# A block-binarised SwiGLU layer on one core: one more weight pair computed with seven products, staged differences on GpSimd

**Trace summary.** One profiled execution on the slowest core, in us unless ns is written; L12 is line 12 of the kernel. 1 busy time (PEld: TensorE's weight loads), 2 busy tenths in 40 slices (PEclk: granted clock), 3 DMA queues, 4 the chain that ended last, 5 costly groups with the idle time before them and its releaser, 6 DMA issues.

```text
span 239.6 us, 2917 instructions
## 1 busy us (share of the span) xinstructions
PE 235.9 (98%) x1084; PEld 197.5 (82%) x1084; DVE 176.8 (74%) x213; ACT 135.5 (57%) x189; POOL 1.2 (0%) x5
## 2 busy tenths in 40 slices
PE   8999999999999999999999999999999999999995
PEld 8998888888887888888888888888888888888884
DVE  4988989996989679799999994887863452523054
ACT  5499989797999789985475541631513131322000
POOL 1000000000000000000000000000000000000000
PEclk9999999999999999999999999999999999999999
DMA  6999902485389945734622202110220760000045
GB/s 187 409 410 408 375 12 42 168 304 189 92 308 307 347 156 191 229 101 200 210 71 75 89 10 80 20 68 0 88 90 0 196 242 0 3 0 0 0 164 186
DMA packets 12509, 36.09 MB, mean 151 GB/s; under 512 B 1360, under 2 KB 2384, under 8 KB 12496
## 3 DMA queue, kind: packets, MB, share of 16 engines
q1 hardware_dynamic: 12352, 35.92, 42.8%
q10 hardware_dynamic: 144, 0.00, 0.0%
HBM read 33.82 MB, written 2.10 MB: 150 GB/s over the span
## 4 chain that ended last, share of the span: by engine, by line
PE 98%; DVE 1%; issue 0%; DVEq 0%
PE psum L473 15%; PE psum L475 15%; PE psum L477 15%; PE psum L569 10%; PE psum L568 10%; PE psum L570 10%; PE psum L368 3%; PE psum L362 3%; PE psum L433 2%; PE psum L410 2%; PE psum L434 2%; PE psum L411 2%; PE psum L396 2%; PE psum L395 2%; PE psum L455 2%; PE psum L454 2%
## 5 line engine op out<-in xcount | busy, mean ns | idle before, releaser
L569 PE MATMUL psum<-w_low,y_high 128*128 128x512 f32 (+1 forms) x114 | 43.9, 385 | 0.0
L570 PE MATMUL psum<-w_high,y_low 128*128 128x512 f32 (+1 forms) x114 | 43.9, 385 | 0.0
L568 PE MATMUL psum<-w_high,y_high 128*128 128x512 f32 (+1 forms) x114 | 43.9, 385 | 0.0
L1065 DVE TENSOR_TENSOR y_low<-hidden,y_high 128x1024 fp32r<-128x1024 f32 x14 | 17.0, 1223 | 25.5 <-ACT y_high L771 25.3
L771 ACT CAST y_high<-hidden 128x1024 fp32r<-128x1024 f32 x14 | 14.7, 1054 | 35.0 <-PE psum L570 35.0
L473 PE MATMUL psum<-y_high,w_high 128*128 128x512 f32 x88 | 34.4, 391 | 0.0
L475 PE MATMUL psum<-y_low,w_high 128*128 128x512 f32 x88 | 34.3, 390 | 0.0
L477 PE MATMUL psum<-y_high,w_low 128*128 128x512 f32 x88 | 34.2, 389 | 0.0
L473 PE MATMUL psum<-y_high,plain_w_high 128*128 128x512 f32 x66 | 25.8, 391 | 0.0
L475 PE MATMUL psum<-y_low,plain_w_high 128*128 128x512 f32 x66 | 25.7, 389 | 0.0
L477 PE MATMUL psum<-y_high,plain_w_low 128*128 128x512 f32 x66 | 25.7, 389 | 0.0
(11 more groups left out here) (108 smaller groups left out, 406.5 us busy)
## 6 DMA issues: line engine op xcount, KB each, us to landing
ring<-in_m SPq DMA_DIRECT2D x34, 512.0 KB, 4.6
ring<-in_w SPq DMA_DIRECT2D x9, 512.0 KB, 3.8
hidden<-in_w SPq DMA_DIRECT2D x6, 512.0 KB, 12.4
scratch<-in_w SPq DMA_DIRECT2D x5, 512.0 KB, 4.3
hidden<-in_x SPq DMA_DIRECT2D x4, 512.0 KB, 5.8
scratch<-in_x SPq DMA_DIRECT2D x1, 2048.0 KB, 10.1
out<-scratch SPq DMA_DIRECT2D x7, 256.0 KB, 2.0
hidden<-in_cond_w SPq DMA_DIRECT2D x2, 128.0 KB, 2.2
```

The lines of the kernel that those rows point to most:

```text
L568: nc.tensor.matmul(dst, h_high, w_high[:, w_set, m], start=start, stop=False, skip_group_check=part)
L569: nc.tensor.matmul(dst, h_high, w_low[:, w_set, m], start=False, stop=False, skip_group_check=part)
L570: return nc.tensor.matmul(dst, h_low, w_high[:, w_set, m], start=False, stop=stop, skip_group_check=part)
L1065: nc.vector.tensor_tensor(h_part(y_low, u), hidden_of(u).rearrange("p (h t) -> p h t", h=2), h_part(y_high, u).bitcast(F32), ALU.subtract)\
```

**Old kernel.**

| | us |
|---|---|
| time, median of 3 runs | 241.85 (241.63 to 242.14) |
| the profiled execution's own time | 241.41 |
| its span | 239.6 |
| TensorE busy | 235.9 (98%) |
| VectorE busy | 176.8 (74%) |
| ScalarE busy | 135.5 (57%) |
| GpSimd busy | 1.2 (0%) |

**Task.**

```python
def _binary_diff_weight(w, base):
    d = w - base
    coeff = jnp.mean(jnp.abs(d))
    return base + coeff * jnp.sign(d)

y = jnp.einsum('bct,bcd->bdt', x, weights[condition])      # x: 32 x 32 x 512
W1, W3 = ...(w1, mean_w1), ...(w3, mean_w3)                # 1792 x 512 each
W2 = ...(w2, mean_w2)                                      # 512 x 1792
gate = jnp.einsum('bsh,ih->bsi', y2, W1)                   # y2: y's 1024 rows of 512
up = jnp.einsum('bsh,ih->bsi', y2, W3)
out = x + jnp.einsum('bsi,hi->bsh', jax.nn.silu(gate) * up, W2)
```

**Change tried.** Pair 2 of gate moves from CLASSIC to SEVEN, so pair 1 alone is computed with eight products and twelve pairs have seven. The differences of all fourteen staged pairs move from VectorE's list to GpSimd, which makes them in order as their loads land. The absolute sums of staged pairs 2 to 6 move from ScalarE to VectorE (a reduction with absolute values); those of 0, 1 and 7 to 13 stay on ScalarE, and one semaphore becomes two. The lists of TensorE, ScalarE and VectorE beside pairs 1 to 3 are written anew, the staged pairs are taken at other steps (ABSORBED), the mean of up's absolute sums moves behind p5 of pair 6, and the loads of staged pairs 1 and 2 wait for other steps. Blank lines are left out of the diff.

```diff
@@ -42,7 +42,7 @@
-    CLASSIC = [1, 2]
+    CLASSIC = [1]
     SEVEN = [q for q in range(1, 2 * PAIRS) if q not in CLASSIC]
@@ -57,7 +57,10 @@
     BLOCKS = 14
-    ABSORBED = ({4: 4, 5: 6, 6: 7, 7: 8, 8: 10, 9: 11, 10: 12, 11: 13}, {4: 5, 7: 9})
+    ABSORBED = ({3: 1, 4: 3, 5: 5, 6: 7, 7: 8, 8: 10, 9: 11, 10: 12, 11: 13}, {3: 2, 4: 4, 5: 6, 7: 9})
+
+
+    ABS_ACT = [0, 1] + list(range(PAIRS, 2 * PAIRS))
     W1_CHUNKS = [(u * UNIT, PAIR) for u in range(0, TILES - 2, 2)] + [
         ((TILES - 2) * UNIT, UNIT),
@@ -176,7 +179,8 @@
         w1_abs_dve = sem("w1_abs_dve")
         diff_ready = sem("diff_ready")
         sign_done = sem("sign_done")
-        abs_done = sem("abs_done")
+        abs_act = sem("abs_act")
+        abs_dve = sem("abs_dve")
         mean_summed = sem("mean_summed")
         coeff_ready = sem("coeff_ready")
@@ -215,6 +219,16 @@
         group_done = sem("group_done")
         result_ready = sem("result_ready")
+        def act_abs(r):
+
+            return sum(i <= r for i in ABS_ACT)
+
+        def abs_summed(engine, r):
+
+            engine.wait_ge(abs_act, act_abs(r))
+            if r + 1 > act_abs(r):
+                engine.wait_ge(abs_dve, r + 1 - act_abs(r))
+
         def chunk(c):
             first, columns = W1_CHUNKS[c]
             return slice(first, first + columns)
@@ -306,12 +320,13 @@
                     sp.wait_ge(t_added, 1)
                 elif r == 1:
                     sp.wait_ge(plain_low_ready, 1)
+                    sp.wait_ge(sums_ready, 3)
                 elif r == 2:
                     sp.wait_ge(plain_low_ready, 2)
-                    sp.wait_ge(sums_ready, 3)
+                    sp.wait_ge(sums_ready, 6)
                 else:
                     sp.wait_ge(sign_done, r - 2)
-                    sp.wait_ge(abs_done, r - 2)
+                    abs_summed(sp, r - 3)
                 sp.dma_start(stage_w[r % 3], w[:, pair]).then_inc(staged_w[r % 3], 16)
                 if r == 0:
                     sp.wait_ge(early_low_ready, 2)
@@ -339,7 +354,7 @@
                 staged(PAIRS + i)
             for q in range(2 * PAIRS, 3 * PAIRS):
                 reload(q)
-            sp.wait_ge(abs_done, 2 * PAIRS)
+            abs_summed(sp, 2 * PAIRS - 1)
             sp.wait_ge(up_drained, PAIRS)
             sp.dma_start(result, x_dram).then_inc(residual_in, 16)
             out_dram = out.rearrange("(g b) c t -> (b c) g t", g=GROUPS)
@@ -353,7 +368,16 @@
         @block.gpsimd
         def _(pool):
+            def absorb(r):
+
+                pool.wait_ge(staged_w[r % 3], 16 * (r // 3 + 1))
+                pool.wait_ge(staged_m[r % 2], 16 * (r // 2 + 1))
+                nc.gpsimd.tensor_tensor(stage_w[r % 3], stage_w[r % 3], stage_m[r % 2], ALU.subtract)\
+                  .then_inc(diff_ready, 1)
+
             nc.gpsimd.memset(mix_diag, 0.0).then_inc(diag_zeroed, 1)
+            for r in range(2 * PAIRS):
+                absorb(r)
         @block.tensor
         def _(pe):
@@ -376,7 +400,7 @@
                     pe.wait_ge(w1_abs_act, ACT_SUMS)
                     bank = psum[:, MEAN_BANK, 0:parts]
                 else:
-                    pe.wait_ge(abs_done, phase * PAIRS)
+                    abs_summed(pe, phase * PAIRS - 1)
                     i = len(SEVEN) if phase == down else nth(phase * PAIRS)
                     if i - 3 < GATE_SEVEN:
                         pe.wait_ge(gate_drained, i - 2)
@@ -385,17 +409,6 @@
                     bank = psum[:, AB_BANKS[i % 3], 0:parts]
                 nc.tensor.matmul(bank, mean_of[:], abs_sum[:, phase, 0:parts], start=True, stop=True)\
                   .then_inc(mean_summed, 1)
-
-            def whole(dst, w_set, column, half):
-
-                for k in range(KT):
-                    n = slice(column + k * P, column + (k + 1) * P)
-                    b = half * KT + k
-                    nc.tensor.matmul(dst, w_high[:, w_set, n], y_high[:, b, :], start=(k == 0), stop=False)
-                    nc.tensor.matmul(dst, w_high[:, w_set, n], y_low[:, b, :], start=False, stop=False)
-                    last = nc.tensor.matmul(dst, w_low[:, w_set, n], y_high[:, b, :], start=False,
-                                            stop=(k == KT - 1))
-                return last
             def early_base(u):
@@ -435,35 +448,24 @@
                                                 stop=(k == KT - 1))
                     last.then_inc(early_sign_summed, 1)
-            def first_pair():
-
-                for t in range(2):
+            def first_pair(t, half):
+
+                if half == 0:
                     if t == 0:
                         pe.wait_ge(early_base_read, 4)
                     else:
                         pe.wait_ge(first_low_ready, 3)
                         pe.wait_ge(early_gate_ready, 1)
-                    for half in range(2):
-                        dst = psum[:, STEP_BANKS[t] + half, :]
-                        for k in range(KT):
-                            if t == 0 and half == 0 and k % 2 == 0:
-                                pe.wait_ge(first_low_ready, k // 2 + 1)
-                            n = slice(t * UNIT + k * P, t * UNIT + (k + 1) * P)
-                            b = half * KT + k
-                            nc.tensor.matmul(dst, w_high[:, 1, n], y_high[:, b, :], start=(k == 0), stop=False)
-                            nc.tensor.matmul(dst, w_high[:, 1, n], y_low[:, b, :], start=False, stop=False)
-                            last = nc.tensor.matmul(dst, w_low[:, 1, n], y_high[:, b, :], start=False,
-                                                    stop=(k == KT - 1))
-                        last.then_inc(classic_summed, 1)
-
-            def classic(q, group):
-
-                t, half = group // 2, group % 2
-                if group == 0:
-                    pe.wait_ge(plain_low_ready, q - 1)
-                if half == 0:
-                    pe.wait_ge(classic_drained, 2 * CLASSIC.index(q) - 1 + t)
-                whole(psum[:, STEP_BANKS[t] + half, :], q % 2, t * UNIT, half).then_inc(classic_summed, 1)
+                dst = psum[:, STEP_BANKS[t] + half, :]
+                for k in range(KT):
+                    if t == 0 and half == 0 and k % 2 == 0:
+                        pe.wait_ge(first_low_ready, k // 2 + 1)
+                    n = slice(t * UNIT + k * P, t * UNIT + (k + 1) * P)
+                    b = half * KT + k
+                    nc.tensor.matmul(dst, w_high[:, 1, n], y_high[:, b, :], start=(k == 0), stop=False)
+                    nc.tensor.matmul(dst, w_high[:, 1, n], y_low[:, b, :], start=False, stop=False)
+                    last = nc.tensor.matmul(dst, w_low[:, 1, n], y_high[:, b, :], start=False, stop=(k == KT - 1))
+                last.then_inc(classic_summed, 1)
             def product(dst, high, low, part, b, start):
@@ -538,11 +540,10 @@
             def first_step(q):
+                first_pair(1, 0)
                 p1(q)
-                classic(q - 1, 1)
+                first_pair(1, 1)
                 p5(q)
-                classic(q - 1, 2)
-                classic(q - 1, 3)
                 p6(q)
                 p3(q)
@@ -550,9 +551,11 @@
                 p1(q)
                 p7(q - 1)
-                if q in (PAIRS - 1, 2 * PAIRS - 1):
-                    mean(q // PAIRS + 1, PAIRS)
+                if q == 2 * PAIRS - 1:
+                    mean(down, PAIRS)
                 p5(q)
+                if q == PAIRS - 1:
+                    mean(up, PAIRS)
                 p2(q - 1)
                 p6(q)
                 p4(q - 1)
@@ -620,8 +623,8 @@
             early_sign(0)
             early_base(1)
             early_sign(1)
-            first_pair()
-            classic(2, 0)
+            first_pair(0, 0)
+            first_pair(0, 1)
             first_step(SEVEN[0])
             for q in SEVEN[1:]:
                 step(q)
@@ -702,16 +705,14 @@
                   .then_inc(sign_done, 1)
             def abs_of_diff(r):
-                nc.scalar.activation(stage_w[r % 3], stage_w[r % 3], ACT.Abs,
-                                     accum_out=abs_sum[:, 1 + r // PAIRS, r % PAIRS:r % PAIRS + 1])\
-                  .then_inc(abs_done, 1)
+                phase, i = 1 + r // PAIRS, r % PAIRS
+                nc.scalar.activation(stage_w[r % 3], stage_w[r % 3], ACT.Abs, accum_out=abs_sum[:, phase, i:i + 1])\
+                  .then_inc(abs_act, 1)
             def plain_high(q):
                 act.wait_ge(full_ready, q - 1)
-                if q == 2 or q == SEVEN[0]:
+                if q == SEVEN[0]:
                     act.wait_ge(early_sign_summed, 4)
-                elif q in CLASSIC:
-                    act.wait_ge(classic_summed, 4 * CLASSIC.index(q) - 4)
                 elif q in SEVEN:
                     if nth(q) >= 3:
                         act.wait_ge(p4_summed, nth(q) - 2)
@@ -724,14 +725,16 @@
             def sums_high(q):
```

(134 more changed lines are left out.)

**Forecast.** TensorE, busy 98% of the span, was taken as the bound: 241.85 us less 1.36 us for six matmuls gives 240.5, and 0.2 us allowed for waits gives 240.7 us, range 240.2 to 243.0.

**After the run.** Change in run time: +3.8%.

The changed kernel takes 251.01 us (median of 4, 250.1 to 251.55) against 241.74 us (241.22 to 242.14) for the kernel before beside it: ratio 1.038, 95% interval 1.0355 to 1.0405. It is 3.8% slower, 9.3 us. The profiled execution took 250.77 us, its span is 249.0 us. Ratios leave out an execution more than 1.5% above its kernel's fastest; that is one in this document, the 250.59 us of the run gpsimd_alone.

What follows compares the result with a forecast made beforehand.

Steps and rivals of the forecast that it cites:

- What TensorE saves: Pair 2 on TensorE: 42 matmuls instead of 48, six fewer at 0.227 us each, 1.36 us off the path.
- The slack of the new lists: VectorE and ScalarE lists: pair 2's and pair 3's combinations ready about 0.8 us before TensorE asks; 0.2 us allowed for waits.
- the price of turn-taking: GpSimd and VectorE alternating SBUF reads: VectorE pushed up to 1.6 us past its slack, about 242.8 us; chance 0.35.
- The length of a subtraction: On GpSimd, reading two operands: perhaps twice a VectorE one, 2.4 us.
- The count: Subtractions on GpSimd that push VectorE past its slack: three, between 30 and 56 us.

Runs made afterwards that it cites:

- gpsimd_alone: The kernel before with only the fourteen subtractions moved from VectorE to GpSimd, pair 2 keeping eight products: 248.59 us, ratio 1.0271 to the kernel before.

**Why the prediction was wrong.**

The forecast was faster, 240.7 us in a range of 240.2 to 243.0; the kernel takes 251.01 us, 9.3 us more than the 241.74 us of the kernel before.

- **The main cause.** GpSimd's fourteen subtractions read two operands in SBUF, the on-chip memory. A VectorE instruction with two operands in SBUF that starts while one of them is at work stands still until it is done (a hold). This happened thirteen times, 0.1 to 2.2 us each and about 20 us in all, and made TensorE, which bounds the kernel, wait nine times for 0.35 to 1.69 us, 9.4 us together. With memsets in place of the subtractions, at the same places and as long (the differences are then left out), the same lists take 240.29 us: 10.7 us less than the 251.01 us of the changed kernel. With the subtractions alone moved to GpSimd in the kernel before, it takes 248.59 us beside 241.93, 2.7% slower (interval 2.1 to 3.3%).
- **What TensorE saves: right.** Six matmuls of 0.227 us, 1.36 us, were to bring 240.5 us. The run with memsets took 240.29 us beside 241.93 us for the kernel before, 1.6 us less (interval 1.0 to 2.0).
- **The slack of the new lists: right without the holds.** VectorE was to deliver pair 2's and pair 3's combinations of weight blocks about 0.8 us before TensorE asks for them. With memsets their low parts are done at 45.76 and 52.70 us, and TensorE's products with them start at 46.48 and 53.27 us: 0.7 and 0.6 us of slack, and no gap above 0.1 us beside these pairs.
- **The step that failed: the price of turn-taking, and with it its chance.** That the two engines take turns at reading SBUF was named as the strongest way to slower, and given 0.35 and 242.8 us: three subtractions between 30 and 56 us were each to push VectorE up to 1.6 us past its slack. That price does not follow from its own terms: on 240.7 us one push gives 242.3 us and three give 245.5, outside the range. The length of a subtraction was right (2.4 us forecast, 2.39 to 2.41 us where nothing disturbs one). The count was not: the holds go on to 135 us, and of TensorE's 9.4 us only 3.1 lie before 56 us. The first subtraction is followed by a gap of TensorE of 0.75 us (and one of 0.35 us 11 us later), the second by 1.25 and 0.71, the third and fourth by 1.57 and 1.69, the seventh and eighth by 1.20 and 0.68, the tenth by 1.24. VectorE can't make a hold of 2 us good at once: with memsets it is still busy 9.0 to 9.8 of every 10 us from 30 to 80 us. An estimate of the most it could come to was at hand: fourteen holds of the forecast's own 2.4 us are 33.6 us, less 14 x 1.14 us of work taken away, plus five absolute sums of 1.13 us, which leaves up to 23 us more for VectorE, and in the kernel before that engine waited only 9.8 us in all between 28 and 149 us.
- **What the profile before could show of it.** Only one large row of GpSimd, a memset, which as the run with memsets shows holds nobody. The Trainium skill, "SBUF — State Buffer", section "Who interferes with whom", says that a VectorE instruction with two SBUF inputs contends with a GpSimd instruction that reads SBUF, not with one that only writes it. The Trainium skill says on that page, in "Summary: rules for kernel authors", that the second of the two to issue blocks until the first has finished. The traces agree: 1.22 us became 3.43 us beside a subtraction, and stayed 1.22 us beside memsets. (Once, at 48.89 us, VectorE's next instruction passed a subtraction that was already waiting; see the last section.) With no row against it, that rule deserved to be the likeliest case and not the lesser one.
- **The load behind it.** With the subtractions back on VectorE and all else as changed, the kernel takes 244.66 us: VectorE's steps are then 10.6 to 10.9 us against TensorE's 9.5. So no placement tried here gives the twelfth pair its 1.36 us: against the 240.29 us with memsets, on GpSimd the holds cost 10.7 us, on VectorE the work itself costs 4.4. Other splits, such as absolute sums on ScalarE with the subtractions on VectorE in the new lists, were not tried.

**What to carry to other kernels.**

Before work goes from VectorE to GpSimd, ask of each instruction what it reads. Beside a GpSimd instruction that reads two operands in SBUF, a VectorE instruction with two operands there must be counted as stopped until that one ends. Here fourteen subtractions of 2.4 us stretched VectorE's instructions by about 1.5 us each, for 1.14 us each taken from it: a loss. Work on GpSimd cost VectorE nothing where it only wrote, or where VectorE read PSUM, in which TensorE's sums land, or a single operand; no kernel that gains by this was run. In the profile such a hold is not an idle time: it stands as an instruction of the same shape that is suddenly up to 2 us longer, so compare the mean of each form before and after. "issue" in the chain is no sign of it: it has 6% here, but also 5% with the subtractions back on VectorE, where no instruction is held.

**What the runs showed of the hardware.**

VectorE instructions with one operand in SBUF are not held. The timelines of the changed kernel, 72 to 75 and 115 to 118 us:
```profile
71.96 2.41 POOL L375 TENSOR_TENSOR ring<-ring 128x1024 f32<-128x1024 f32 x1 [6.47 <-DMA ring<-in_m]
...
72.52 1.21 DVE L964 TENSOR_REDUCE abs_sum<-scratch 128x1 f32<-128x1024 f32 x1
...
73.65 1.53 DVE L1019 TENSOR_TENSOR plain_w_low<-ring,plain_w_high 128x768 fp32r<-128x768 f32 x1
...
115.94 3.02 POOL L375 TENSOR_TENSOR ring<-ring 128x1024 f32<-128x1024 f32 x1 [8.85 <-DMA ring<-in_m]
...
116.81 1.22 DVE L1067 TENSOR_TENSOR hidden<-psum,hidden 128x1024 f32<-128x1024 f32 x1
```
The reduction (one operand) and the product of a PSUM and an SBUF operand keep their 1.21 and 1.22 us inside a subtraction; L1019, the split of a weight with two SBUF operands, starts 0.72 us before the subtraction ends and is 0.58 us longer than its 0.95. The hold works both ways: GpSimd's subtractions that meet a running two-operand instruction of VectorE last 2.5 to 3.3 us instead of 2.4.

A GpSimd instruction that waits can be passed by VectorE's next one. The timelines of the changed kernel, 48 to 50 us, seen once:
```profile
48.02 0.95 DVE L1019 TENSOR_TENSOR plain_w_low<-ring,plain_w_high 128x768 fp32r<-128x768 f32 x1
...
48.58 3.25 POOL L375 TENSOR_TENSOR ring<-ring 128x1024 f32<-128x1024 f32 x1 [13.86 <-DMA ring<-in_m]
...
48.89 0.69 DVE L1007 TENSOR_TENSOR scratch<-ring 128x512 f32<-128x512 f32 x1
...
49.61 2.50 DVE L1011 TENSOR_TENSOR scratch<-scratch,ring 128x256 f32<-128x256 f32 x1
```
The subtraction starts while L1019 runs. L1007, which subtracts one block in SBUF from others, starts after it and still keeps its 0.69 us; the subtraction ends at 51.83 us, 2.41 us after 49.42, near L1007's end. L1011 is the one that is held.
